# One decoder layer on one core: four small products are spread between feed-forward halves, a load is moved behind the last unit's transfers, and a ninth score tile gets its mask from ScalarE

## The chip, the cores and the metric

The kernel runs on 1 core of a Trainium2 chip. TensorE (PE in the profile, with its weight loads as PEld), VectorE (DVE), ScalarE (ACT), GpSimd (POOL) and SyncE (SP, which issues most DMAs) each run their own instruction stream and wait for one another through semaphores. The metric is the device time of one execution in microseconds (us); of timed runs the median is taken.

## The reference, cut to what matters

One pre-norm decoder layer on x of 32 rows (batch entries) by 256 positions by 256 features: a causal self-attention with latent projections and rotary positions, a cross-attention to `ctx_1024` with a mask, and a feed-forward net of 1024 hidden units with fp8 rounding.

```python
# x, ctx_1024: [32, 256, 256]; mask: [1, 1, 256, 256]
x = x + _L0_attn_ref(_layernorm(x), Wqa, Wqb, Wkva, Wkvb, Wout, bout)      # 16 heads of 16, 4 key heads, causal
x = x + _L0_xattn_ref(_layernorm(x), ctx, ctx, mask, wq, bq, wk, bk, wv, bv, wo, bo)
x = x + _L0_ffn_ref(_layernorm(x), w1, b1, w2, b2)                          # relu, fp8 (4, 3) hidden, 16-bit result

# inside _L0_attn_ref
q = (x @ Wqa @ Wqb).reshape(b, s, H, D)
kv = (x @ Wkva @ Wkvb).reshape(b, s, KVH, D, 2)
# inside _L0_xattn_ref
scores = jnp.einsum('bhqd,bhkd->bhqk', query, key_h) * scale
scores = jnp.where(mask == 0, -1e9, scores); attn = softmax(scores)
```

## The kernel before, in words

The 32 rows are taken two at a time in 16 groups. A body of the program handles one group: its self-attention, then the first half of its cross-attention. Three stages overlap across bodies: in the body of group i the cross-attention of group i-1 is finished at the start, its feed-forward net runs between the other work, and the self-attention queries, keys and values of group i+1 are made. Body 0 has no group before it and body 15 none after it; bodies 1 to 14 are a loop and alike. The order of instructions on each engine is written out by hand; PSUM banks are handed out by position in lists of users (`body_users`, line 47).

A loop body runs through these stages, with their names in the code:

- `attend(1)`: the second half of the cross-attention of the group before, 16 tiles (E2). ScalarE takes the exponentials (L780), VectorE takes the minimum of each tile with a bound that holds the mask (`bound`, L1051), except for tiles in `MASK_ADDED` (3 and 15), where TensorE adds the mask (L1417) instead. Four units of output leave PSUM through ScalarE (L773, `o_sb`). For each of them SP moves the heads to `inT` (L388) and the sums of the softmax to `sums2` (L390).
- S1: 12 tiles of self scores on TensorE (L1334 to L1349) whose row maxima VectorE takes (`row_max`, L1019). After tile 3 VectorE waits for the sums of all four units (`o2_moved`) and inverts them (L1184, `inverse`). SP then spreads the inverses (L397), and GpSimd multiplies (L547).
- `attend(0)`: 12 tiles of exponentials and of products with the values (E1).
- The middle: the out projection, transposes of normalised rows, the cross queries of the two rows of the group (`query2`, L1297, for b = 0 and b = 1), and the next group's `query1` (L1305, twice, a contraction over 64 rows), `key1` (L1311, 32 rows) and `value1` (L1321, 32 rows). Tiles h0, h1 and h2 of the feed-forward net (L1281, weights `w1`) are made here too, h1 and h2 in halves (`hidden_half`).
- S2: 16 tiles of cross scores (L1369) whose maxima VectorE takes. Three PSUM buffers go round (`CROSS_BUF`: score 0, score 1 and `o_pair`). ScalarE writes the mask into a buffer ahead of the product (`premask`, L828), except for the tiles in `PE_MASKED` (2 and 8), where TensorE adds it with two products (L1374). The rest of the hidden tiles (`hidden_part`, L1570) and the second feed-forward product (L1586) stand between the tiles, and ScalarE copies the hidden tiles out (`hidden`, L803 and L804).

ScalarE copies each small product out of PSUM: q0, q1 and k by `turn` (L687), the values by `values1` (L838). When q1 and k are out, SP swaps halves of them (`swap_pairs`, L422 and L423), between its transfers of cross queries for b = 0 and for b = 1 (`put_query2`, L380), and GpSimd applies the rotary tables (L568, L574). For each row the cross query is cut into three parts: ScalarE the first (L813) and second (L821), VectorE the rest (L1084) and the third (L1090). After the last group, `attend(END, 1, ...)` and the feed-forward net of group 15 run alone.

Of the kernel before, what the change touches and what calls it, by code (L numbers as in the profile page):

```python
# [21 lines left out]
HEADS, KV_HEADS, HD = 16, 4, 16  # L22
# [22 lines left out]
def body_users(prev, nxt):  # L45


    def p(*names):
        return list(names) if prev else []

    def n(*names):
        return list(names) if nxt else []

    attention = (["k2_0"] + p("m2T_1") + ["v2_0", "k2_1", "m1T_0", "v2_1"] + p("out2_0", "out2_1")
                 + ["m1T_1", "o1t0", "o1t1", "oT1_0", "o1t2"])
    middle = (["out1_0"] + p("xnT3_0", "xnT3_1") + ["o1t3"] + n("xnT1_0", "xnT1_1") + p("h0") + ["oT1_1"]
              + n("qa") + ["xnT2_0", "out1_1", "q2_0"] + n("q0", "k", "q1", "v_0", "v_1") + p("h1") + ["xnT2_1", "q2_1"]
              + p("h2"))
    scores = p("h3", "h4", "h5", "h6", "h7") + ["m2T_0"] + p("ffn0", "ffn1")
    return over(2, attention) + over(4, middle, 1) + over(2, scores)  # L60
# [65 lines left out]
def layer(nc, d):  # L126
# [9 lines left out]
    with ExitStack() as stack:  # L136
# [152 lines left out]
        CROSS_BUF = [0, 1, 2] * 4 + [0, 1, 0, 1]  # L289
        PE_MASKED = (2, 8)  # L290
        CROSS_USES = [CROSS_BUF.count(n) for n in range(3)]
# [13 lines left out]

        def bounded(a, t):


            added = (2, N1 - 1) if a == 0 else MASK_ADDED
            return t - sum(m < t for m in added) if t not in added else None  # L310
# [41 lines left out]
        def _(sp):  # L352
# [80 lines left out]
            def body(i, prev, nxt):  # L433
                st = BODY(i)
                if prev:
                    put_neg(st, 1, 1)
                    for n in range(1, 3):
                        put_part("q1", n, i)
                        put_part("k1", n, i)
                    for u in range(UNITS - 1):  # L440
                        put_outputs2(i - 1, u)
                if nxt:
                    sp.wait_ge(xn_ready[0], i + 1)
                    sp.wait_ge(x1b_ready, i + 1)
                    sp.dma_start(x_in[:, :, :], x_v[i + 1]).then_inc(x_loaded, 16)
                if prev:
                    put_outputs2(i - 1, UNITS - 1)
                    put_inverses2(i - 1)
                put_neg(st, 0, 0)
                put_part("k2", 0, i)  # L450
                put_neg(st, 0, 1)
                for n in range(1, 3):
                    put_part("k2", n, i)
                for b in range(GB):
                    for n in range(3):
                        put_query2(n, b, i)
                    if nxt and b == 0:
                        swap_pairs(st)
                if nxt:
                    sp.wait_ge(small_full[st.bank("v2_1")], st.this("v2_1"))  # L460
                    sp.dma_start(ctxT[:, :, :], ctx_v[i + 1]).then_inc(ctx_loaded, 16)
                put_neg(st, 1, 0)
                if nxt:
                    put_part("q1", 0, i + 1)
                    put_part("k1", 0, i + 1)
# [213 lines left out]
        def _(act):  # L679
# [208 lines left out]
            def body(i, prev, nxt):  # L888
# [29 lines left out]
                if nxt:  # L918
                    turn(st, "q0", q1f[:, 0, :])
                    turn(st, "k", k1f[:, :], rows=KV_HEADS * HD)  # L920
                query2_second(st, 0)
                if nxt:
                    turn(st, "q1", q1f[:, 1, :])
                    values1(st)
                turn_batch(st, "xnT2_1", 1, inT)
                premask(i, 0)
                if prev:
                    hidden(st, [1])
                query2_first(st, i, 1)
                query2_second(st, 1)  # L930
                premask(i, 1)
                if prev:
                    hidden(st, [2])
# [44 lines left out]
        def _(dve):  # L978
# [185 lines left out]
            def cross_bounds(st, g, i=None):  # L1164
                for t in range(N2):
                    if bounded(1, t) is not None:
                        bound(g, t)
# [83 lines left out]
        def _(pe):  # L1251
# [150 lines left out]
            def cross_shifted(g, t):  # L1402
# [5 lines left out]
                for c in range(2):  # L1408
                    for j in range(2):
# [3 lines left out]
                                        Q2[:, b, h, :], start=j == 0,  # L1413
                                        stop=bounded(1, t) is not None, skip_group_check=True)
                if bounded(1, t) is None:
                    for c in range(2):
# [4 lines left out]
            def times_v(st, a, g, t):  # L1421
# [4 lines left out]
                if s == 0:  # L1426
                    if positive(o_before):
                        pe.wait_ge(o_free[ob], o_before)
                    if a == 1 and u < 2:
                        pe.wait_ge(small_free[2 + ob], st.opened(2 + ob))  # L1430
                        n, before = cross_tile(g, 11)
                        pe.wait_ge(score_free[n], before + 1)
                m = bounded(a, t)
                if m is None:
# [191 lines left out]
            def body(i, prev, nxt):  # L1626
# [61 lines left out]
                if nxt:  # L1688
                    pe.wait_ge(small_free[st.bank("qa")], st.this("qa"))
                    query1(st, 0)  # L1690
                    key1(st)
                    query1(st, 1)
                    for r in range(2):
                        value1(st, r)
                if prev:
                    hidden_half(st, 1, 0)
                pe.wait_ge(xn_ready[1], GB * i + 2)
                turned_batch(st, "xnT2_1", 1, xn)
                if prev:
                    hidden_half(st, 1, 1)  # L1700
                batch_copied(st, "xnT2_1")
                query2(st, 1)
                if prev:
                    hidden_half(st, 2, 0)
                    hidden_half(st, 2, 1)

# [123 lines left out]
```

## Time and profile before

| what | value |
|---|---|
| median of 3 runs | 1722.83 us (1722.61 to 1724.03) |
| the profiled execution, its own time | 1731.51 us |
| its span in the trace | 1729.9 us |
| mean granted TensorE clock | 0.975 |
| busy: PE, DVE, ACT, POOL | 1624.3, 1202.4, 1112.9, 762.7 us |

Times in the trace count from the start of the span. A clock of 1.00 is the full granted clock of TensorE (2.4 GHz), 0.50 is the lower of the two levels (1.2 GHz). An entry such as `[0.40 <-ACT score L828]` says that the engine stood idle for 0.40 us ahead of the instruction, and what ended that. In the chain of waits each row is a start, a length and what the end of the execution depended on in that time; an instruction that stands in it at the same place in every body marks the length of a body.

### The profile page before, as it was taken

What the parts mean: (1) busy time and instruction counts of PE and PEld (TensorE: products, weight loads), DVE (VectorE), ACT (ScalarE), POOL (GpSimd) and SP (SyncE); (2) the same over time, 40 slices, a digit from 0 to 9 for tenths busy, and PEclk for the clock granted to TensorE, in tenths of its full rate; (3) what the DMA queues carried; (4) which work ended last, traced back from release to release, by engine and by line L of the source; (5) the groups of instructions that cost most, each with busy time, mean ns of one, the idle gap of its engine ahead of it and who ended that gap; (6) DMA issues with size and microseconds to landing.
All of it is one profiled execution on the core that took longest, in us unless ns stands there. A gap on an engine that the chain in (4) does not pass through costs nothing.

```text
span 1729.9 us, 33640 instructions
## 1 busy us (share of the span) xinstructions
PE 1624.3 (94%) x11886; PEld 983.3 (57%) x11886; DVE 1202.4 (70%) x1768; ACT 1112.9 (64%) x1733; POOL 762.7 (44%) x1010
## 2 busy tenths in 40 slices
PE   3979999999999999999999999999999999999988
PEld 1545555656556565555656556565655556565555
DVE  4567496685858769486775858678585866848583
ACT  4455685766668566675856568586666857667574
POOL 2351454643445553444554345465434546343410
PEclk9969999999999999999999999999999999999999
DMA  7455464664547456453754646366464646645420
GB/s 177 63 83 83 59 84 77 87 110 64 95 59 97 80 81 105 64 93 52 103 91 64 111 64 94 62 97 100 64 103 62 88 77 87 107 67 77 64 33 13
DMA packets 106238, 140.17 MB, mean 81 GB/s; under 512 B 12385, under 2 KB 74242, under 8 KB 105954
## 3 DMA queue, kind: packets, MB, share of 16 engines
q1 hardware_dynamic: 103090, 130.96, 50.9%
q0 software_dynamic: 2352, 8.26, 1.5%
q10 hardware_dynamic: 768, 0.57, 0.1%
q8 instruction: 18, 0.29, 0.1%
q14 instruction: 10, 0.08, 0.0%
HBM read 21.29 MB, written 8.39 MB: 17 GB/s over the span
## 4 chain that ended last, share of the span: by engine, by line
PE 65%; POOL 7%; DMA 7%; DVE 6%; issue 6%; ACT 6%; SPq 2%; POOLq 0%; ACTq 0%; DVEq 0%
PE o_pair L1450 12%; PE score L1411 8%; PE small L1570 5%; PE small L1281 4%; PE o_pair L1281 4%; DMA o<-inverse 4%; PE small L1297 3%; PE small L1586 3%; PE score L1369 3%; PE small L1536 3%; POOL P L606 2%; DMA sums<-o_sb 2%; DVE negmax L1019 2%; PE small L1463 2%; POOL rstd L502 2%
## 5 line engine op out<-in xcount | busy, mean ns | idle before, releaser
L1019 DVE TENSOR_REDUCE negmax<-score 128x4 f32<-128x1024 f32 (+1 forms) x384 | 456.7, 1215 | 58.9 <-PE score L1369 22.1
L780 ACT ACTIVATE P<-score 128x1024 f32<-128x1024 f32 x448 | 446.6, 1026 | 46.6 <-PE score L1388 13.0
L1051 DVE TENSOR_TENSOR P<-P,cross_bound 128x1024 f32<-128x1024 f32 x224 | 265.9, 1246 | 33.1 <-ACT P L780 32.1
L1450 PE MATMUL o_pair<-P,V 128*32 128x256 f32 (+1 forms) x4096 | 280.6, 363 | 7.8 <-POOL P L606 5.0
L828 ACT ACTIVATE score<-cross_q 128x1024 f32<-128x1024 bf16 x192 | 196.0, 1021 | 39.9 <-DVE negmax L1019 35.5
L1450 PEld LDWEIGHTS o_pair<-P,V 128*32 128x32 f32 x4096 | 87.9, 108 | 133.5 <-issue 79.7
L1570 PE MATMUL small<-xnT,w 128*128 128x256 f32 x600 | 157.9, 381 | 0.0
L1411 PE MATMUL score<-Q,K 99*128 99x256 bf16 x1024 | 156.0, 278 | 1.6 <-ACT P L780 1.1
L1369 PE MATMUL score<-K,Q 96*128 96x256 bf16 x768 | 121.1, 282 | 25.2 <-ACT score L828 22.5
L1411 PEld LDWEIGHTS score<-Q,K 99*128 99x128 bf16 x1024 | 83.8, 98 | 102.7 <-ACT P L780 72.9
L557 POOL TENSOR_TENSOR x<-x,ffn 128x1024 f32<-128x1024 f32 x15 | 32.9, 2192 | 247.0 <-DVE negmax L1019 247.0
L507 POOL TENSOR_TENSOR rstd<-vareps,minus_half 128x2 f32<-128x2 f32 x32 | 22.3, 696 | 236.1 <-DVE vareps L1000 236.1
L606 POOL TENSOR_SCALAR_AFFINE_SELECT P<-P 128x512 f32<-128x512 f32 (+1 forms) x160 | 121.6, 760 | 0.0
L1369 PEld LDWEIGHTS score<-K,Q 96*128 96x128 bf16 x768 | 72.1, 99 | 70.3 <-ACT score L828 38.9
L1570 PEld LDWEIGHTS small<-xnT,w 128*128 128x128 f32 x600 | 103.5, 191 | 13.5
L1084 DVE SCALAR_TENSOR_TENSOR q2f<-small,bq,q2p 128x256 f32<-128x256 f32 x64 | 28.0, 480 | 112.7 <-ACT q2p L813 112.7
L1334 PE MATMUL score<-K,Q 96*128 96x256 bf16 x512 | 79.5, 279 | 24.6 <-DVE negmax L1019 18.5
L773 ACT ACTIVATE o_sb<-o_pair 128x512 f32<-128x512 f32 x128 | 75.9, 593 | 40.9 <-PE o_pair L1450 40.9
L514 POOL TENSOR_TENSOR negrest<-negmax,negparts 128x32 f32<-128x32 f32 x64 | 15.4, 240 | 193.4 <-ACT negparts L739 193.4
L1039 DVE RECIPROCAL rsum<-small 128x16 f32<-128x16 f32 x63 | 16.2, 258 | 113.6 <-PE small L1463 113.6
L1334 PEld LDWEIGHTS score<-K,Q 96*128 96x128 bf16 x512 | 44.7, 99 | 74.4 <-DVE negmax L1019 35.5
L1019 DVE TENSOR_REDUCE negmax<-o_pair 128x4 f32<-128x1024 f32 x64 | 78.3, 1223 | 12.5 <-PE o_pair L1374 12.5
(202 smaller groups left out, 3154.7 us busy)
## 6 DMA issues: line engine op xcount, KB each, us to landing
K<-k2p SPq DMA_DIRECT2D x96, 256.0 KB, 6.2
Q<-q2p SPq DMA_DIRECT2D x192, 128.0 KB, 4.6
Q<-q1p SPq DMA_DIRECT2D x90, 256.0 KB, 6.1
x_in<-in_x SPq DMA_DIRECT2D x16, 512.0 KB, 4.0
ctxT<-in_ctx SPq DMA_DIRECT2D x16, 512.0 KB, 5.9
k2f<-q1f SPq DMA_DIRECT2D x32, 256.0 KB, 5.6
inT<-o_sb SPq DMA_DIRECT2D x60, 128.0 KB
o<-inverse SPq DMA_DIRECT2D x60, 128.0 KB
```

What stands on the lines that cost most here:

```text
L606: G.affine_select(out=p, in_=p, compare_op=ALU.is_ge, fill=0.0, base=0, pattern=[[0, heads], [1, 128]], channel_multiplier=-1).then_inc(pr ...
L773: A.activation(o_sb[:, u % 2, :], o_ps[b], ACT.Copy).then_inc(o_free[b], 1)
L780: A.activation(P[:, t % 4, :], score[b][:, :, :], ACT.Exp, scale=SCALE).then_inc(score_free[b], 1)
L828: A.activation(cross_bufs[n][:, :, :].rearrange("p c (j k) -> p (c j) k", j=2), cross_q[:, t // 4 % 2, :].unsqueeze(1).broadcast_to([128, ...
L1019: V.tensor_reduce(negmax[:, k, h:h + 1024 // w], s.rearrange("p (h w) -> p h w", w=w), AX.X, ALU.max, negate=True).then_inc(score_free[b], 1)
L1051: V.tensor_tensor(p, p, cross_bound[:, t % 2, :].unsqueeze(1).broadcast_to([128, 4, SEQ]), ALU.min).then_inc(probs_masked[1], 1)
L1281: last = T.matmul(bank[0:rows, :], w[:, c, cols], src[:, c, :], start=c == 0, stop=c == NC - 1)
L1334: T.matmul(score[n][:, j // 2, SEQ * (j % 2):SEQ * (j % 2) + SEQ], Q1[0:KROWS, 4 * s + j, SEQ * b + 128:SEQ * b + 256], K1[0:KROWS, s, SEQ ...
L1369: last = T.matmul(cross_bufs[n][:, c, SEQ * j:SEQ * j + SEQ], Q2[0:KROWS, b, h, 128 * (k % 2):128 * (k % 2) + 128], K2[0:KROWS, h, SEQ * b ...
L1411: last = T.matmul(score[n][:, c, SEQ * j:SEQ * j + SEQ], K2[:, h, SEQ * b + 128 * kb:SEQ * b + 128 * kb + 128], Q2[:, b, h, :], start=j == ...
L1450: last = T.matmul(o_ps[ob][32 * j:32 * j + 32, SEQ * gg + q0:SEQ * gg + SEQ], v, p, start=s == 0, stop=end, tile_position=(0, 32 * j), ski ...
L1570: last = T.matmul(bank[:, half], w1[:, c, 128 * t:128 * t + 128], xnT3[:, c, half], start=p == 0, stop=c == NC - 1, skip_group_check=True)
```

## The change

Four things change. Names of lines below are those of the kernel before.

1. In the middle of a body the small products of the next group no longer follow one another. `query1(0)` is followed by half of h1, `query1(1)` by the transposes of the second row, `key1` moves behind the second `query2`, and the two `value1` stand between the halves of h2. ScalarE's copies move with them, and the PSUM banks of the middle are handed out in the new order.
2. SP issues the load of the next rows `x_in` (L445) behind the transfers of the fourth unit, not between those of the third and the fourth.
3. `PE_MASKED` holds tile 2 only: the mask of cross tile 8 is copied by ScalarE.
4. In the last `attend(END, 1, ...)` alone, TensorE adds the mask of tiles 3, 7, 11 and 15, so that VectorE has 12 tiles to bound and not 14.

```diff
-              + n("qa") + ["xnT2_0", "out1_1", "q2_0"] + n("q0", "k", "q1", "v_0", "v_1") + p("h1") + ["xnT2_1", "q2_1"]
-              + p("h2"))
+              + n("qa") + ["xnT2_0", "out1_1", "q2_0"] + n("q0") + p("h1") + n("q1") + ["xnT2_1", "q2_1"]
+              + n("k") + p("h2") + n("v_0", "v_1"))
...
-        PE_MASKED = (2, 8)
+        PE_MASKED = (2,)
...
+            last = isinstance(g, int) and g == NG - 1
+            added = (2, N1 - 1) if a == 0 else range(3, N2, 4) if last else MASK_ADDED
...
-                    for u in range(UNITS - 1):
+                    for u in range(UNITS):
                         put_outputs2(i - 1, u)
                 if nxt:
                     sp.wait_ge(xn_ready[0], i + 1)
                     sp.wait_ge(x1b_ready, i + 1)
                     sp.dma_start(x_in[:, :, :], x_v[i + 1]).then_inc(x_loaded, 16)
                 if prev:
-                    put_outputs2(i - 1, UNITS - 1)
                     put_inverses2(i - 1)
...
                 if nxt:
                     turn(st, "q0", q1f[:, 0, :])
-                    turn(st, "k", k1f[:, :], rows=KV_HEADS * HD)
                 query2_second(st, 0)
                 if nxt:
                     turn(st, "q1", q1f[:, 1, :])
-                    values1(st)
                 turn_batch(st, "xnT2_1", 1, inT)
                 premask(i, 0)
                 if prev:
                     hidden(st, [1])
                 query2_first(st, i, 1)
+                if nxt:
+                    turn(st, "k", k1f[:, :], rows=KV_HEADS * HD)
                 query2_second(st, 1)
                 premask(i, 1)
+                if nxt:
+                    values1(st)
                 if prev:
                     hidden(st, [2])
...
                     query1(st, 0)
-                    key1(st)
+                if prev:
+                    hidden_half(st, 1, 0)
+                if nxt:
                     query1(st, 1)
-                    for r in range(2):
-                        value1(st, r)
-                if prev:
-                    hidden_half(st, 1, 0)
                 pe.wait_ge(xn_ready[1], GB * i + 2)
                 turned_batch(st, "xnT2_1", 1, xn)
                 if prev:
                     hidden_half(st, 1, 1)
                 batch_copied(st, "xnT2_1")
                 query2(st, 1)
+                if nxt:
+                    key1(st)
                 if prev:
                     hidden_half(st, 2, 0)
+                if nxt:
+                    for r in range(2):
+                        value1(st, r)
+                if prev:
                     hidden_half(st, 2, 1)
```

On TensorE, in the middle of a loop body, the kernel before has this after `query2(0)` (`wqb`, `wk1` and `wv1` are the weights of the small products, `w1` those of the feed-forward net, `ident` with `xn` is a transpose):

```order
L1305 MATMUL small1<-qaT,wqb 128x512
L1311 MATMUL o_pair<-qaT,wk1 64x512
L1305 MATMUL o_pair<-qaT,wqb 128x512
L1316 REGISTER_ALU
L1321 MATMUL small0<-wv1,qaT 128x64 x2
L1321 MATMUL small1<-wv1,qaT 128x64 x2
L1279 REGISTER_ALU
L1281 MATMUL o_pair<-xnT3,w1 128x512
L1474 MATMUL o_pair<-ident,xn 128x128 x4
L1281 MATMUL o_pair<-xnT3,w1 128x512
```

The changed kernel has this at the same place (its line numbers are two higher):

```order
L1307 MATMUL small1<-qaT,wqb 128x512
L1283 MATMUL o_pair<-xnT3,w1 128x512
L1307 MATMUL o_pair<-qaT,wqb 128x512
L1472 REGISTER_ALU
L1476 MATMUL small0<-ident,xn 128x128 x4
L1283 MATMUL o_pair<-xnT3,w1 128x512
L1492 REGISTER_ALU
L1299 MATMUL small1<-inT,wq2 128x256 x4
L1311 REGISTER_ALU
L1313 MATMUL o_pair<-qaT,wk1 64x512
L1283 MATMUL o_pair<-xnT3,w1 128x512
L1323 MATMUL small0<-wv1,qaT 128x64 x2
```

The second value product and the second half of h2 follow. The run of small products is broken up, and `query2(1)` (L1299 here) now comes ahead of the key and the values.

On SP, at the end of `attend(1)` in a loop body, the kernel before has this (`sums` is `sums2`):

```order
L388 DMA inT<-o_sb 64x2x256
L390 DMA sums<-o_sb 8x1x256
L445 ISA
L445 DMA x_in<-in_x 128x4x256
L388 DMA inT<-o_sb 64x2x256
L390 DMA sums<-o_sb 8x1x256
L397 DMA o<-inverse 128x1x256 x4
```

The changed kernel has this:

```order
L389 DMA inT<-o_sb 64x2x256
L391 DMA sums<-o_sb 8x1x256
L389 DMA inT<-o_sb 64x2x256
L391 DMA sums<-o_sb 8x1x256
L446 ISA
L446 DMA x_in<-in_x 128x4x256
L398 DMA o<-inverse 128x1x256 x4
```

The load of 512 KB has moved past the two transfers of the fourth unit and now stands right ahead of the inverses.

## Rows read from the trace of the kernel before

**Rows 1.** Chain of waits, bodies 1, 2, 7, 8 and 15: start, us, what.

```profile
158.36 0.07 DVE inverse L1184
...
263.42 1.75 DVE inverse L1184
...
776.32 1.75 DVE inverse L1184
...
877.15 1.75 DVE inverse L1184
...
1595.01 1.74 DVE inverse L1184
```

**Rows 2.** Busy time in stretches of two middles: window, length, engines, clock, DMA.

```profile
817.10:823.10 6.00, 6.00 (x24) 3.10 (x23) 4.07 (x12) 3.35 (x7) 0.71 (x2) 1.00 0.29 58
...
918.00:923.10 5.10, 5.10 (x17) 2.29 (x15) 3.39 (x12) 2.59 (x6) 0.69 (x1) 1.00 0.17 43
923.10:930.00 6.90, 6.90 (x19) 4.38 (x19) 0.68 (x1) 3.30 (x7) 2.77 (x4) 0.51 1.12 143
```

**Rows 3.** Chain of waits in the middle of body 7.

```profile
819.02 1.05 PE small L1305 x2
...
823.15 1.06 PE o_pair L1281 x2
...
824.65 0.86 PE o_pair L1281 x2
825.51 1.91 PE small L1297 x8
```

**Rows 4.** VectorE in order of time, bodies 3 and 7: start, us, instruction, idle.

```profile
419.40 2.48 DVE L1090 TENSOR_TENSOR q2p<-q2f,q2p 128x512 bf16<-128x512 f32 x1 [0.70 <-ACT q2p L821]
...
829.88 0.69 DVE L1090 TENSOR_TENSOR q2p<-q2f,q2p 128x512 bf16<-128x512 f32 x1 [0.70 <-ACT q2p L821]
830.49 2.35 DVE L1019 TENSOR_REDUCE negmax<-score 128x4 f32<-128x1024 f32 x2
```

**Rows 5.** GpSimd in order of time, the first rotary product, bodies 3 and 7.

```profile
418.98 2.35 POOL L568 TENSOR_TENSOR q1f<-q1f,cosq 128x1024 f32<-128x1024 f32 x1 [5.12 <-DMA k2f<-q1f]
...
830.98 2.35 POOL L568 TENSOR_TENSOR q1f<-q1f,cosq 128x1024 f32<-128x1024 f32 x1 [5.12 <-DMA k2f<-q1f]
```

**Rows 6.** Who waited for whom: us in total, times, longest.

```profile
DVE inverse L1184 <- DMA sums<-o_sb: 14.6, 15, 2.4
```

**Rows 7.** SP's issues at the end of `attend(1)`, body 8: start, us, DMA.

```profile
871.77 0.56 SPq L390 DMA_DIRECT2D sums<-o_sb  x1
872.60 0.42 SPq L445 DMA_DIRECT2D x_in<-in_x  x1
...
874.49 0.57 SPq L390 DMA_DIRECT2D sums<-o_sb  x1
```

**Rows 8.** VectorE in order of time, S1 of body 8.

```profile
877.15 1.74 DVE L1184 RECIPROCAL inverse<-sums 32x256 f32<-32x256 f32 x1 [0.87 <-DMA sums<-o_sb]
```

**Rows 9.** TensorE in order of time, S1 and S2.

```profile
828.95 0.60 PE L1369 MATMUL score<-K,Q 96*128 96x256 bf16 x4
...
830.82 0.61 PE L1369 MATMUL score<-K,Q 96*128 96x256 bf16 x4 [0.40 <-ACT score L828]
...
845.77 0.37 PE L1582 MATMUL small<-b2q,ones 1*128 1x512 f16 x1 [0.17 <-ACT hq L804]
...
880.02 0.61 PE L1334 MATMUL score<-K,Q 96*128 96x256 bf16 x4 [1.13 <-DVE negmax L1019]
```

**Rows 10.** Chain of waits, the mask of tile 8 on TensorE.

```profile
840.56 0.45 PE o_pair L1374 x2
```

**Rows 11.** ScalarE in order of time, the mask of tile 1, body 7.

```profile
829.75 1.01 ACT L828 ACTIVATE score<-cross_q 128x1024 f32<-128x1024 bf16 x1
```

**Rows 12.** Groups of instructions by line: busy, mean ns, idle before them.

```profile
L828 ACT ACTIVATE score<-cross_q 128x1024 f32<-128x1024 bf16 x192 | 196.0, 1021 | 39.9 <-DVE negmax L1019 35.5
```

**Rows 13.** TensorE in order of time, the last `attend`.

```profile
1680.59 0.85 PE L1450 MATMUL o_pair<-P,V 128*32 128x256 f32 x8 [1.76 <-DVE P L1051]
```

More of the change, by code:

```diff
@@ L304, in layer, with bounded @@
         BOUNDED = (N1 - 2, N2 - len(MASK_ADDED))
-        def bounded(a, t):
-            added = (2, N1 - 1) if a == 0 else MASK_ADDED
+        def bounded(a, t, g=None):
+            last = isinstance(g, int) and g == NG - 1
+            added = (2, N1 - 1) if a == 0 else range(3, N2, 4) if last else MASK_ADDED
             return t - sum(m < t for m in added) if t not in added else None
@@ L1165, in cross_bounds @@
                 for t in range(N2):
-                    if bounded(1, t) is not None:
+                    if bounded(1, t, g) is not None:
                         bound(g, t)
@@ L1413, in cross_shifted @@
                                         Q2[:, b, h, :], start=j == 0,
-                                        stop=bounded(1, t) is not None, skip_group_check=True)
-                if bounded(1, t) is None:
+                                        stop=bounded(1, t, g) is not None, skip_group_check=True)
+                if bounded(1, t, g) is None:
                     for c in range(2):
@@ L1432, in times_v @@
                         pe.wait_ge(score_free[n], before + 1)
-                m = bounded(a, t)
+                m = bounded(a, t, g)
                 if m is None:
@@ L1690, in body @@
                     query1(st, 0)
-                    key1(st)
-                    query1(st, 1)
-                    for r in range(2):
-                        value1(st, r)
                 if prev:
                     hidden_half(st, 1, 0)
+                if nxt:
+                    query1(st, 1)
                 pe.wait_ge(xn_ready[1], GB * i + 2)
```

## Prediction

> **What bounds the kernel now.** I read the chain of waits first, taking one instruction that stands in it in every body as a ruler. VectorE's inverse starts at 776.32 in body 7 and at 877.15 in body 8: a body of 100.83 us [rows 1]. From body 2 to body 15 it moves from 263.42 to 1595.01, which is 1331.59 us for 13 bodies. At 100.83 us each they would take 1310.8 us, so 20.8 us are excess. Bodies come in two lengths, and body 8, which follows, is a long one. Then I read the busy time by stretches, to see where a long body differs. In body 7 TensorE goes through the four small products at a clock of 1.00 and stays there. In body 8 it is busy for 5.10 of 5.10 us up to 923.10, and then has a clock of 0.51 for 6.9 us [rows 2]. What it did before the fall is that same run of small products, from 819.02 to 823.15 in body 7, 4.13 us without a full-width product [rows 3]. A stage is worth what its last wait is worth: in S1 that is VectorE, with TensorE idle for 1.13 us behind it [rows 9]; in S2 it is a three-way ring of TensorE, ScalarE and VectorE.
>
> **The change part by part, against the profiled execution of 1731.51 us.**
>
> *The small products (term A).* Nothing is removed, so the instructions cost TensorE what they did; only their company changes. After the change no two small products are neighbours, and the longest run without a full-width product is one query and four transposes, 1.05 and (from 824.21 to 824.65) 0.44 us, 1.5 in place of 4.13 [rows 3]. I take the fall of the clock in the middle to be gone. That gives back the 20.8 us of bodies 2 to 14. Body 1 lasts 158.36 to 263.42, 105.06 us, 4.23 above 100.83; of this 1.5 is its longer wait for the sums (2.4 against 0.87, below), and 2.7 is counted. A = 23.5 us. From below it is zero, if the clock falls as often as before; from above, 23.5 is all there is of it.
>
> The Trainium skill (TensorE: Matmul & The Clock Gate, section "HAM oscillation — how this bites in real kernels") puts a falling clock down to gaps in which TensorE sits idle between bursts. The trace disagrees here, since TensorE was busy for 5.10 of 5.10 us when the clock fell [rows 2]. By that rule alone the order of busy products changes nothing and A is zero: the first rival.
>
> A holds a second loss, which comes with the late TensorE. In body 3 VectorE's L1090 took 2.48 us, because GpSimd's rotary product had started 0.42 us before it; in body 7 the same instruction took 0.69 us and GpSimd began 1.10 us after it started [rows 4, 5]. The price of meeting is 1.79 us. Now the second `query2` comes ahead of the key and the values, so L1090 comes some 2 us earlier (the key and the values, which it no longer waits for: 4.13 less two queries of 1.05 [rows 3]). GpSimd's start stays, since it hangs on the swap of q1, which SP issues at about the same time as before. The margin grows from 1.1 to about 3 us.
>
> *The load behind the last unit (term B).* Before, `x_in` (512 KB) is issued at 872.60, ahead of the last sums at 874.49 [rows 7], and VectorE waits 0.87 us for these [rows 8]. All the waits of this kind are 14.6 us in 15 times, the longest 2.4 [rows 6]; without that one they are 0.87 on average. The sums of the unit before go out at 871.77 into a quiet queue, and I take the last ones to arrive as quickly once nothing stands ahead of them, which is before VectorE is ready for them. What is late next is TensorE, which now waits 1.13 us for VectorE just behind this place [rows 9], so 0.87 fits into that. The chain behind the inverse (SP's spreading, GpSimd's products, the sum that lets the exponentials start) starts earlier by the same 0.87. The load itself goes out about 2.5 us later (872.60 against 875.06, the end of the last issue [rows 7]). VectorE wants it after its inverse and eight more maxima at 1.2 us each [rows 4, 8], over 11 us on, which hides it; without that cover it would cost what it is late. B = 14 x 0.87 = 12.2 us for the 14 loop bodies, from below 0, if `x_in` now delays the inverses by as much as the sums gain.
>
> *The order of copies and the ninth mask (term C).* With L1090 about 2 us earlier, VectorE's first maximum no longer stands behind it at 830.49 but behind tile 0, which TensorE begins at 828.95 [rows 4, 9]. A full-width half behind a small product takes 1.06 us, behind others 0.86 [rows 3]; there are two more such places now, so tile 0 begins about 0.4 later, at 829.35, and the maximum at about 829.9, 0.6 earlier. TensorE's wait of 0.40 for the mask of tile 1 [rows 9] goes, since that copy (829.75 [rows 11]) comes over 1 us earlier. The third copy of the stage waits for the first maximum and so starts 0.6 earlier. Tile 8 costs TensorE 0.45 less [rows 10] and ScalarE one copy more, 1.01 us [rows 11]. TensorE waits at 845.77 for ScalarE's last hidden copy [rows 9], and that copy stands behind the new mask. But the masks on ScalarE wait for maxima 39.9 us in 16 bodies, 2.5 in each [rows 12], and a longer queue takes up such waits: I take about 1 of the 2.5 to stand ahead of that copy. From the front: 0.6 earlier, 1.0 of waits taken up, less 1.01, is about 0.55 per body. The upper bound is 0.85 (the copy costs nothing, and TensorE gets its 0.40 and 0.45), the lower one minus 0.6 (0.4 gained, the copy all on the path). I stay at 0.55, since the waits that can hide the copy are more than twice the copy. 14 x 0.55 = 7.7 us.
>
> The new queues that this makes: SP's swap of k waits for a copy that comes later, and the six query transfers for b = 1 stand behind it. That copy comes right after the first part of the query, which those transfers wait for anyway. They are due at tile 8, some 10 us later. Tile 2 on TensorE now waits for the copy of h2; that comes about 1.5 us ahead of it.
>
> *The last attention (term D).* TensorE gets two masks more, 0.45 each [rows 10]. That of tile 7 falls into its wait of 1.76 us for VectorE [rows 13], that of tile 11 may cost 0.45. VectorE is spared two tiles after that wait is over. Zero, between plus 0.5 and minus 2 (if the lower clock after that wait goes with it).
>
> Sum: 23.5 + 12.2 + 7.7 = 43.4 us. The profiled execution would take 1688.1; it lies 8.7 above the median, and I carry this offset through: 1722.8 - 43.4 = 1679.4 us. If the timed runs hold three long bodies fewer than the profiled one, A is smaller by 8.7 and the result 1688.
>
> **The rivals.**
>
> *The clock falls as before.* For it: the same products are still there, all within some 10 us. Against it: the clock of 1.00 in body 7, where only the position of the run in time differed. A goes: 1702.9.
>
> *ScalarE sets the pace of S2.* For it: TensorE already waits for its last hidden copy, and for its mask of tile 1 [rows 9]. Each body is 0.6 longer where it was to be 0.55 shorter: 14 x 1.15 = 16.1, and 1695.5.
>
> *The load delays the inverses.* For it: it stands right ahead of them in SP's order. Against it: SP is done with it at about 875.5, and the inverse takes 1.74 us from 876.3 on [rows 8]. B goes: 1691.6.
>
> *Slower: the mixed stretch runs at the lower clock in every body.* From the first query to the last half of h2 it is about 10 us long (four small products, four halves, the transposes and `query2`). If full-width products between small ones don't hold the clock, it may be low throughout, where now some bodies escape. Price: body 8 had 6.9 us at 0.51; at half speed 10 us cost about 4.9 us, 68.6 in 14 bodies. 1679.4 + 68.6 = 1748.0. It decides from the tenth body of the 14 on, where 43.4 + 3.4 are used up. Against it: in body 7 products of both kinds share the stretch after 820 and the clock held [rows 2].
>
> **How the numbers follow.** The forecast has 0.58, with a range of its own from 1666 to 1692. The clock as before has 0.12, ScalarE's pace 0.15, the delayed inverses 0.08, the slower case 0.05, and the clock as before together with ScalarE's pace 0.02 (1719.0). The predicted time is 1679. The range for 8 in 10 goes from 1664, where C is at its upper end and D and body 0 give some more, to 1704, which takes in the three smaller gains. What can be told from no change is 0.2%, 3.4 us. Faster: 0.58 + 0.12 + 0.15 + 0.08 = 0.93. Same: 0.02. Slower: 0.05.
>
> **What would show it.** A: a clock of 1.00 through the middle of every loop body, bodies of one length near 99.4 us, and no L1090 above 0.9 us. B: no wait of VectorE's inverse for the sums, and TensorE's 1.13 us at that place shorter. C: 240 copies by L828 in place of 224, no 0.40 us wait at tile 1, and the first product of the second feed-forward step sooner behind `query2(0)`. The forecast is wrong if stretches at 0.5 remain in the middles, if TensorE's waits for L828 grow in S2, or if VectorE's wait moves from the sums to another place of S1.

## The result: 1706.5 us, faster, but less than half of what was forecast

| what | before | after |
|---|---|---|
| median of the timed runs | 1723.43 us (1722.61, 1722.83, 1724.03, 2306.91) | 1706.52 us (1703.59 to 1707.25) |
| ratio | | 0.990, interval 0.9881 to 0.9920 |
| the profiled execution, its span | 1731.51, 1729.9 us | 1706.39, 1704.7 us |
| mean granted TensorE clock | 0.975 | 0.983 |

Without the one run of 2306.91 us the median before is the 1722.83 that the prediction started from. The median after lies 2.5 us above the end of the range, and 27 us above the predicted 1679. The ruler of [rows 1] gives, in the chain of waits of the kernel after (start, us, what):

```profile
152.79 1.75 DVE inverse L1186
255.67 1.75 DVE inverse L1186
...
762.26 1.75 DVE inverse L1186
863.58 1.75 DVE inverse L1186
...
1572.75 1.74 DVE inverse L1186
```

All bodies from 2 on now have one length, 101.3 us. Body 8 was a long one before; by stretches (window, length, engines, clock, DMA) it now reads:

```profile
863.58:964.90 101.32, 97.98 (x739) 59.01 (x738) 73.39 (x109) 69.13 (x108) 48.70 (x63) 1.00 0.56 84
```

The clock is 1.00 throughout, where [rows 2] had 0.51 for 6.9 us, and it stays there from 130 to 1676 us. So the large term came as forecast. But a body was to take 99.4 us, and takes 101.32: it is 0.49 longer than a body without a fall was before, 100.83.

TensorE shows where. These are the second cross query's start and the start of E2 (L1411, after: L1413) in body 7, of the kernel before:

```profile
817.13 1.24 PE L1297 MATMUL small<-inT,wq 128*128 128x256 f32 x5
...
851.32 1.22 PE L1411 MATMUL score<-Q,K 99*128 99x256 bf16 x8
```

And of the kernel after:

```profile
803.09 1.24 PE L1299 MATMUL small<-inT,wq 128*128 128x256 f32 x5
...
836.78 1.22 PE L1413 MATMUL score<-Q,K 99*128 99x256 bf16 x8
```

34.19 us have become 33.69: S2 did end 0.50 earlier, as term C wanted (0.55). The next rows are the start of E2 in time order: first of the kernel before, then of the one after. GpSimd (POOL) subtracts the first part of the row maxima (`negrest`, L514), ScalarE needs that for its next copy (L745) and stands in order, with the next exponential behind it; VectorE's `bound` (L1051, after: L1053) works on the first exponential.

```profile
851.78 1.15 POOL L596 TENSOR_TENSOR k1p<-k1f,k1p 64x512 bf16<-64x512 f32 x1
852.89 0.24 POOL L514 TENSOR_TENSOR negrest<-negmax,negparts 128x32 f32<-128x32 f32 x1
853.47 1.17 POOL L521 TENSOR_TENSOR negparts<-negrest,negparts 128x32 bf16<-128x32 f32 x1 [0.34 <-ACT negparts L745]
...
853.31 2.41 DVE L1051 TENSOR_TENSOR P<-P,cross_bound 128x1024 f32<-128x1024 f32 x2 [1.44 <-ACT P L780]
```

```profile
837.68 1.15 POOL L596 TENSOR_TENSOR k1p<-k1f,k1p 64x512 bf16<-64x512 f32 x1
838.80 1.30 POOL L514 TENSOR_TENSOR negrest<-negmax,negparts 128x32 f32<-128x32 f32 x1
...
838.77 1.23 DVE L1053 TENSOR_TENSOR P<-P,cross_bound 128x1024 f32<-128x1024 f32 x1 [1.44 <-ACT P L780]
...
840.13 0.23 ACT L745 ACTIVATE negparts<-negrest 128x32 bf16<-128x32 f32 x1 [1.39 <-POOL negrest L514]
...
841.33 0.61 PE L1413 MATMUL score<-Q,K 99*128 99x256 bf16 x4 [1.17 <-ACT P L780]
```

GpSimd comes to L514 only when it has cut the next group's queries and keys (L596), 35.76 us after the query before and 35.71 after the change: S2's gain did not move it. VectorE's bound did move with S2, from 36.18 to 35.68. So their order turned round. Before, L514 was 0.42 us ahead and took 0.24; after, it starts 0.03 us behind the bound and takes 1.30. ScalarE then waits 1.39 us and TensorE 1.17. The Trainium skill (SBUF — State Buffer, section "SBUF: two separate sides") describes the ports that VectorE and GpSimd share as an exclusive lock: whichever starts first has it for the whole instruction. The trace agrees: L514 ends 0.10 us after the bound's 1.23 are over. All 13 bodies from 2 on have this order. Over the whole execution the waits (us, times, longest) of the kernel after are:

```profile
ACT negparts L745 <- POOL negrest L514: 43.0, 49, 2.0
PE score L1413 <- ACT P L780: 18.0, 16, 1.6
...
DVE inverse L1186 <- DMA sums<-o_sb: 8.4, 15, 1.5
```

The first two were 18.7 and 1.1 us before. The third answers to [rows 6]: 14.6 has become 8.4 and not nothing. The rows behind it are SP's issues and VectorE's inverse in body 8 (to be read against [rows 7, 8]):

```profile
860.62 0.62 SPq L389 DMA_DIRECT2D inT<-o_sb  x1
861.29 0.55 SPq L391 DMA_DIRECT2D sums<-o_sb  x1
862.11 0.41 SPq L446 DMA_DIRECT2D x_in<-in_x  x1
...
863.58 1.74 DVE L1186 RECIPROCAL inverse<-sums 32x256 f32<-32x256 f32 x1 [0.49 <-DMA sums<-o_sb]
```

### The profile page after: what moved, and what is told of

Same layout as the page of the kernel before. It is cut to its first block, busy times and chain, and to the rows that moved or that the text cites. A ratio compares the mean times of both kernels' runs of the same rounds, so it can differ in the third digit from the quotient of the medians.

```text
span 1704.7 us, 33624 instructions
## 1 busy us (share of the span) xinstructions
PE 1596.7 (94%) x11858; PEld 959.6 (56%) x11858; DVE 1193.7 (70%) x1766; ACT 1125.3 (66%) x1749; POOL 761.8 (45%) x1010
## 4 chain that ended last, share of the span: by engine, by line
PE 57%; POOL 19%; DMA 8%; DVE 5%; issue 4%; ACT 4%; SPq 3%; POOLq 0%; ACTq 0%; DVEq 0%
PE o_pair L1452 12%; PE score L1413 7%; PE o_pair L1283 5%; PE small L1572 5%; DMA o<-inverse 4%; PE small L1299 3%; PE small L1538 3%; POOL P L606 2%; PE score L1371 2%; PE small L1283 2%; PE small L1465 2%; DMA sums<-o_sb 2%; ACT P L780 2%; POOL x L526 2%; POOL q1f L581 2%
## 5 line engine op out<-in xcount | busy, mean ns | idle before, releaser
L1053 DVE TENSOR_TENSOR P<-P,cross_bound 128x1024 f32<-128x1024 f32 x222 | 265.1, 1247 | 52.2 <-ACT P L780 51.9
L1413 PE MATMUL score<-Q,K 99*128 99x256 bf16 x1024 | 157.6, 277 | 18.5 <-ACT P L780 18.0
L1413 PEld LDWEIGHTS score<-Q,K 99*128 99x128 bf16 x1024 | 82.5, 98 | 122.4 <-ACT P L780 93.7
L514 POOL TENSOR_TENSOR negrest<-negmax,negparts 128x32 f32<-128x32 f32 x64 | 31.2, 488 | 157.8 <-ACT negparts L739 157.8
L1336 PE MATMUL score<-K,Q 96*128 96x256 bf16 x512 | 78.8, 277 | 18.5 <-DVE negmax L1021 12.2
L1283 PE MATMUL o_pair<-xnT,w 128*128 128x512 f32 x172 | 90.0, 618 | 0.0
```

What stands on the lines that cost most here:

```text
L1053: V.tensor_tensor(p, p, cross_bound[:, t % 2, :].unsqueeze(1).broadcast_to([128, 4, SEQ]), ALU.min).then_inc(probs_masked[1], 1)
L1283: last = T.matmul(bank[0:rows, :], w[:, c, cols], src[:, c, :], start=c == 0, stop=c == NC - 1)
L1336: T.matmul(score[n][:, j // 2, SEQ * (j % 2):SEQ * (j % 2) + SEQ], Q1[0:KROWS, 4 * s + j, SEQ * b + 128:SEQ * b + 256], K1[0:KROWS, s, SEQ ...
L1413: last = T.matmul(score[n][:, c, SEQ * j:SEQ * j + SEQ], K2[:, h, SEQ * b + 128 * kb:SEQ * b + 128 * kb + 128], Q2[:, b, h, :], start=j == ...
```

## The experiments

The theory after the first look: GpSimd's queue and its meeting with VectorE at the start of E2 eat what S2 gains, and half of the sums' wait is left because their own unit's heads stand ahead of them. The main rival: the ninth copy itself costs ScalarE what the bodies lost. Medians below are of runs in turn with the kernel before on the same chip (its medians there: 1726.8 for the first four, 1727.7 for the next, 1726.9 for the last); ratios are to it. These medians lie some 4 us above the 1722.83 of the first comparison, so between rounds ratios and bodies tell more than times. "Body" is the usual length of a loop body from 2 on, from the chain.

**Part 1 alone (small products and copies).**

```diff
-        PE_MASKED = (2,)
+        PE_MASKED = (2, 8)
...
-            last = isinstance(g, int) and g == NG - 1
+            last = False
...
-                    for u in range(UNITS):
+                    for u in range(UNITS - 1):
...
+                    put_outputs2(i - 1, UNITS - 1)
```

> Part 1 of the change alone. Theory (the changed kernel lost in the start of E2 what it won in S2, since the remainder of the second row's maxima, L514, stands in GpSimd's queue behind the cutting of the next queries and keys): no stretch at a clock of 0.50 in the loop bodies; S2 ends as late after query2(0) as before, so L514 is not waited for and all bodies are near 100.9 us long; about 1700 us. Rival 1 (the mask copy of tile 8 on ScalarE itself costs its 1.0 us in each body): bodies of 100.3, about 1692. Rival 2 (the run of small products is not what lowers the clock): bodies of 103.7 remain, about 1723.

1702.65 us, ratio 0.9857 (0.9831 to 0.9883); no fall of the clock in the middle of a loop body (one of 3.4 us is left at 156.48, near the start of body 1), all bodies from 2 on from 100.4 to 101.2, mostly 100.7 to 100.8. This part alone does at least as well as the whole change: parts 2 to 4 together gave nothing.

**Part 2 alone (the load).** The kernel before with SP's load behind the fourth unit.

```diff
-                    for u in range(UNITS - 1):
+                    for u in range(UNITS):
...
-                    put_outputs2(i - 1, UNITS - 1)
```

> Part 2 alone. Theory: the last sums are late for two reasons, the load ahead of them and the 128 KB of heads of their own unit; only the first goes, so the wait of the inverse falls from 0.87 to 0.49 us a body, and the long bodies with the low clock remain: 14 x 0.38 = 5 us less than before, about 1718. Rival (the load was the only reason): the wait is gone, 14 x 0.87 = 12 us less, about 1711.

1720.62 us, ratio 0.9951 (0.9931 to 0.9971). Its chain holds both lengths:

```profile
978.27 1.75 DVE inverse L1183
1078.74 1.75 DVE inverse L1183
1182.34 1.75 DVE inverse L1183
```

100.47, which is 0.36 less than before, and then 103.60: the load is worth about 0.37 a body and doesn't touch the clock, which falls in the middle of seven of the bodies 2 to 14, as it did before.

**The ninth mask back on TensorE.**

```diff
-        PE_MASKED = (2,)
+        PE_MASKED = (2, 8)
```

> The changed kernel with tile 8's mask on TensorE again. Theory: S2 ends 0.4 to 0.5 us later, VectorE's first bound of E2 no longer meets L514 on GpSimd, ScalarE's wait for L514 (1.39) is nearly gone and bodies are 100.5 us long: 14 x 0.8 = 11 less, about 1695. Rival 1 (the copy costs its ScalarE time): 14 x 1.0, about 1692, with ScalarE's wait for L514 as long as with the copy.

1695.72 us, ratio 0.9813 (0.9788 to 0.9838), body 100.37. Undoing part 3 gives 0.95 per body. The start of E2 shows by what:

```profile
833.86 0.24 POOL L514 TENSOR_TENSOR negrest<-negmax,negparts 128x32 f32<-128x32 f32 x1
...
834.26 2.41 DVE L1053 TENSOR_TENSOR P<-P,cross_bound 128x1024 f32<-128x1024 f32 x2 [1.44 <-ACT P L780]
```

VectorE comes 0.40 behind GpSimd again, and L514 takes 0.24. That fits both the theory and the rival; the next run parts them.

**The subtraction taken from GpSimd**, the ninth copy staying on ScalarE.

```diff
-                cut_rest(1, i, 1)
...
+                blocks = slice(NBLK // GB, NBLK)
+                dve.wait_ge(neg_step[1], NEG_STEPS * (GB * g + 1) + 1)
+                V.tensor_tensor(negrest[:, blocks, :], negmax[:, blocks, :], negparts[1][:, blocks, 0:HEADS],
+                                ALU.subtract).then_inc(neg_step[1], 1)
```

> The changed kernel with the remainder of the second row's maxima (L514 for b = 1 of the cross scores) computed by VectorE ahead of its first bound, not by GpSimd; the ninth copy stays on ScalarE. Theory: ScalarE's wait of 1.39 and TensorE's wait of 1.17 at the start of E2 go, bodies are 100.1 us long, 14 x 1.2 = 17 less, about 1690. Rival 1 (the copy itself costs): no change, 1706.

1691.0 us, ratio 0.9796 (0.9768 to 0.9824), body 100.19 (1.13 less). The copy is still there and the loss is gone, so the rival falls. VectorE's own subtraction now meets GpSimd's cut of the keys and takes 1.07, but the bound right behind it starts all the same:

```profile
830.14 1.07 DVE L1168 TENSOR_TENSOR negrest<-negmax,negparts 128x32 f32<-128x32 f32 x1 [0.47 <-ACT negparts L738]
831.14 1.21 DVE L1052 TENSOR_TENSOR P<-P,cross_bound 128x1024 f32<-128x1024 f32 x1
```

**One more addition on GpSimd**, ahead of the cut of the keys' third part; and the same with the subtraction on VectorE.

```diff
+                    G.tensor_tensor(k1s[:, :], k1s[:, :], k1s[:, :], ALU.add)
```

> The changed kernel with one more addition on GpSimd (some 1.2 us, its result not used) ahead of the cutting of the third part of the new keys k1, so that the subtraction at the start of E2 (negrest, L514) comes later by that much. It changes k1's residual numbers, so its output is not the reference's. Theory (GpSimd's queue ahead of that subtraction sets the start of E2 in every body): each body gets longer by 1.0 to 1.2 us, to about 102.4, and the time rises by some 16 us, to about 1722. Rival 1 (the late subtraction is only seen beside another cause, such as ScalarE's ninth copy): the body grows by less than 0.4, the time stays below 1712. Rival 2 (the two engines' meeting alone costs, 1.30 for 0.24, and not the queue): the subtraction now comes after VectorE's bound, takes 0.24, and the body grows by 0.2 or nothing.

> The same added operation on GpSimd, in the kernel whose second negrest subtraction is made by VectorE at the start of E2's bounds (1691.0 without the addition). It changes k1's residual numbers as well. Theory (GpSimd is on the path only through that subtraction): the body stays at 100.2 and the time at about 1691. Rival 1 (GpSimd's length of work before E2 also reaches the path in another way, by the rotary products, the masks or the stacking of k1): the body gets longer by up to 1.2 us, the time up to 1708.

With the subtraction on GpSimd: 1722.12 us, ratio 0.9972 (0.9958 to 0.9985), body 102.09, and three of 103.6 and the first of 105.27, in which the clock fell (last section). With it on VectorE: 1694.56 us, ratio 0.9813 (0.9794 to 0.9833), body 100.33. GpSimd's work reaches the path almost only through that one subtraction (0.77 a body with it, 0.14 without). The size of the first was off: 0.77 a body and not 1.0 to 1.2, and the time of 1722 was reached only with the help of the clock's falls. Its rows show two meetings in a row, in which VectorE's bound first waits for the cut and then L514 for the bound:

```profile
437.65 1.14 POOL L596 TENSOR_TENSOR k1p<-k1f,k1p 64x512 bf16<-64x512 f32 x1
438.76 1.22 POOL L514 TENSOR_TENSOR negrest<-negmax,negparts 128x32 f32<-128x32 f32 x1
...
437.88 2.00 DVE L1054 TENSOR_TENSOR P<-P,cross_bound 128x1024 f32<-128x1024 f32 x1 [1.44 <-ACT P L781]
```

**The sums ahead of their heads**, and the same together with the subtraction on VectorE.

```diff
+                sp.dma_start(sums2[8 * u:8 * u + 8, :], o_sb[1:128:32, u % 2, :]).then_inc(o2_moved[u % 2], 16)
                 sp.dma_start(inT[64 * gp:64 * gp + 64, :, SEQ * b:SEQ * b + SEQ],
...
-                sp.dma_start(sums2[8 * u:8 * u + 8, :], o_sb[1:128:32, u % 2, :]).then_inc(o2_moved[u % 2], 16)
```

> The changed kernel, with each unit's sums of outputs sent ahead of its 128 KB of heads in SyncE's row. Theory (the sums come late to VectorE's inverse because their own unit's heads stand ahead of them, 2.20 us to land, and the rest of that wait, 0.49 us per body, lies on the path): the wait falls to about 0.1 or none, each loop body gets 0.4 us shorter, about 101.32 to 100.9, and the time falls by some 6 us, to about 1700. Rival 1 (the wait is hidden, since the next body waits at its E2 for GpSimd anyway): the wait goes, the body stays at 101.3 and the time at 1706. Rival 2 (the sums are late by their own landing, and not by the queue): the wait stays at 0.49 and the time at 1706.

> Both repairs in one: the changed kernel with the second negrest subtraction on VectorE and the sums sent ahead of their unit's heads. Theory: the two waits lie one behind the other and add, bodies of about 99.75 us, time about 1684. Rival 1 (one hides the other): the better of the two alone, about 1691. Rival 2 (with the start of E2 released another wait takes the place): 1688 or more, with a wait near the inverse or at E2 that grew by as much.

1708.91 us (ratio 0.9891, 0.9873 to 0.9910), body 101.78; together 1697.56 us (0.9828, 0.9808 to 0.9849), body 100.67. Both bodies got 0.46 to 0.48 longer, against every theory. The row of the inverse says why:

```profile
866.25 1.74 DVE L1186 RECIPROCAL inverse<-sums 32x256 f32<-32x256 f32 x1 [0.96 <-DMA inT<-o_sb]
```

One semaphore counts both transfers, and VectorE waits for the sum. Whichever goes second sets the inverse, and the 128 KB of heads are a worse second than the 8 KB of sums: VectorE waits 0.96 us for them, where it waited 0.49.

**The sums first and counted by themselves**; the same with the subtraction on VectorE; and that with the ninth mask back on TensorE.

```diff
+        sums_moved = [sem(f"sums_moved{n}") for n in range(2)]
...
+                sp.dma_start(sums2[8 * u:8 * u + 8, :], o_sb[1:128:32, u % 2, :]).then_inc(sums_moved[u % 2], 16)
...
-                sp.dma_start(sums2[8 * u:8 * u + 8, :], o_sb[1:128:32, u % 2, :]).then_inc(o2_moved[u % 2], 16)
...
-                            dve.wait_ge(o2_moved[n], 32 * (UNITS // 2) * i)
+                            dve.wait_ge(sums_moved[n], 16 * (UNITS // 2) * i)
```

GpSimd's wait for the heads counts these alone now, and ScalarE, before it fills `o_sb` again, waits for both counts.

> The changed kernel with the sums of each unit sent ahead of its heads and counted by a semaphore of their own, so that VectorE's inverse waits for the 8 KB of sums and not for the 128 KB of heads as well. Theory (the inverse waits for the second of the two transfers that SyncE issues 0.6 us apart and counts as one; when only the order was turned, the heads were the second and the wait grew from 0.56 to 0.96 per body, and the body by 0.46): the wait falls to 0.1 or none, and each loop body gets 0.4 to 0.55 us shorter, from 101.32 to about 100.85, the time about 1700. Rival 1 (the landing itself, not the other transfer, makes the sums late): the wait stays near 0.5 and the time at 1706. Rival 2 (the wait goes, and what follows it waits for GpSimd's products of the whole sums instead): the body stays at 101.3 and the time at 1706.

> The same, in the kernel whose second negrest subtraction is made by VectorE (1691.0 without it). Theory: the two waits lie one behind the other, so their removals add: bodies of 99.6 to 99.8 us, time about 1684. Rival 1 (another wait takes the place of the inverse's): the body stays at 100.2, the time at 1691.

> The last one with the ninth cross tile's mask put back on TensorE. Theory (with GpSimd off the path at E2, ScalarE's copy of the ninth mask gains its share of S2 as forecast): the body gets 0.3 to 0.5 us longer than without this, about 100.1 to 100.2, the time 5 to 8 us longer, about 1690. Rival (the ninth copy is worth nothing, or costs, also when GpSimd doesn't stand behind it): the body is the same or shorter, the time 1684 or less.

Alone: 1694.81 us, ratio 0.9821 (0.9799 to 0.9843), more than forecast. The inverse's wait is gone. In the trace the last sums of a body now land 1.70 us after their issue (452.09 to 453.79), with nothing of their unit ahead; behind the heads it was 2.20. The chain shows two lengths of body at one clock of 1.00:

```profile
354.84 1.74 DVE inverse L1188
454.47 1.74 DVE inverse L1188
554.12 1.74 DVE inverse L1188
654.86 1.74 DVE inverse L1188
```

99.63, 99.65, then 100.74. The start of E2 in the first and in the third of these:

```profile
431.33 0.24 POOL L515 TENSOR_TENSOR negrest<-negmax,negparts 128x32 f32<-128x32 f32 x1
...
431.33 2.67 DVE L1055 TENSOR_TENSOR P<-P,cross_bound 128x1024 f32<-128x1024 f32 x2 [1.44 <-ACT P L782]
...
431.60 0.23 ACT L746 ACTIVATE negparts<-negrest 128x32 bf16<-128x32 f32 x1 [0.30 <-POOL negrest L515]
...
630.64 1.32 POOL L515 TENSOR_TENSOR negrest<-negmax,negparts 128x32 f32<-128x32 f32 x1
...
630.63 1.22 DVE L1055 TENSOR_TENSOR P<-P,cross_bound 128x1024 f32<-128x1024 f32 x1 [1.44 <-ACT P L782]
```

They start within 0.01 us of each other; who got in first is read from the lengths, 0.24 or 1.32 for GpSimd's subtraction. Of the bodies 2 to 13, the six in which GpSimd gets in first take 99.63 to 99.65, the six in which VectorE does 100.72 to 100.74: the meeting costs 1.09, inside one kernel, with all else alike. The same two lengths stand in the run with the sums ahead of their heads (100.69 in two bodies, 101.78 in the others).

With the subtraction on VectorE: 1683.58 us, ratio 0.9750 (0.9729 to 0.9772), every body from 2 on 99.62 to 99.66. This beats both kernels, and it is the version to keep. With the mask back on TensorE: 1685.30 us, ratio 0.9762 (0.9740 to 0.9784), body 99.91. So the ninth copy, with GpSimd off the path, is worth 0.27 per body, a little under the 0.3 expected; the two times differ by less than their scatter.

**The last attention's masks as before (part 4 undone).**

```diff
-            last = isinstance(g, int) and g == NG - 1
+            last = False
```

> The changed kernel with the last attention's masks added as before the change (its fourth part undone). The end, from the last inverse to the end of the span, was 134.89 us before and 131.95 after. Theory (this part is worth nothing, since those stages wait for VectorE's maxima and ScalarE): the end stays at 132 and the time at 1706; the 2.9 us come from the clock, which was granted another way there. Rival 1 (the part gives the 2.9 us): the end is 134.9, the time 1709. Rival 2 (it costs, as the added bounds fill VectorE): the end and the time are 1 to 2 us shorter.

1705.45 us (1701.81 to 1707.31), ratio 0.9880 (0.9859 to 0.9901): no difference from 1706.52 that can be told. From the last inverse to the end of the span it took 132.7 us, 132.0 with the part. But that stretch takes 132.0 to 133.9 us in the runs that hold the part, so such a difference can't be told from nothing. In the three bodies where GpSimd happened to be first a body took 100.24, elsewhere 101.3.

## Why the prediction was wrong, step by step

| term | forecast | found, in the profiled executions |
|---|---|---|
| A, the clock in the middles | 23.5 | 23.5: 20.8 in bodies 2 to 14, 2.7 in body 1 (there with a second fall, outside the middle) |
| B, the sums | 12.2 | 14 x 0.38 = 5.3 |
| C, S2 | 7.7 | 14 x 0.21 = 3.0 (100.83 less 0.38, less 100.24) |
| the meeting at E2 | not seen | minus 14 x 1.08 = minus 15.1 (101.32 less 100.24) |
| D | 0 | the end 2.9 shorter, not shown to come from part 4 |
| body 0 | 0 | 5.6 (158.36 to 152.79) |
| sum | 43.4 | 25.2 (spans 1729.9 to 1704.7) |

The 100.24 is the body of the changed kernel in which GpSimd gets in first, from the run with part 4 undone; the rows of S2 and of the meeting are differences to it.

*A was right.* Part 1 alone takes the falls out of the middles, the load alone leaves them, and no run that holds part 1 has one there. Before, each of the seven falls of bodies 2 to 14 came 46 to 47 us behind the inverse with TensorE busy for all of the 7 us ahead of it, as in bodies 3 and 5 (columns as in [rows 2]):

```profile
404.10:411.10 7.00, 7.00 (x29) 4.00 (x27) 4.07 (x12) 3.49 (x8) 0.71 (x2) 1.00 0.25 50
608.90:615.90 7.00, 7.00 (x28) 4.01 (x27) 4.07 (x12) 3.54 (x8) 0.99 (x2) 1.00 0.30 54
```

So a wait of TensorE is not what brought them. That the company of the small products is the reason fits this; which of the moves does it, and whether the copies and banks that moved with them have a share, was not tested. The forecast's second half of A held too. VectorE's third query part (L1092), which had lasted up to 2.48 us [rows 4], now has its minimum, median and longest at 692, 693 and 693 ns, and in body 7 GpSimd's rotary product starts 3.09 us after it (813.88 and 816.97), as the margin of "about 3 us" said. Most of the 5.6 us of body 0 came with part 1 too: the inverse of body 1 starts at 153.59 with it alone, at 158.21 with the load alone, at 158.36 before. By what they came, and by what the end got 2.9 us shorter, stays open.

*B was mis-sized.* The step that failed: "I take the last ones to arrive as quickly once nothing stands ahead of them". Something did, the unit's own heads (2.20 us from issue to landing behind them, 1.70 without), and a count that takes in both. The last body of the kernel before loads no `x_in`, and its chain row could have told:

```profile
1592.74 2.18 DMA sums<-o_sb
```

2.18 us without the load, 2.57 with it in body 8, 2.20 after the change: the load was worth 0.38, not 0.87. That a gain here "fits into" TensorE's wait behind it was right, though: that wait went from 1.13 to 0.75 in body 8. The wait of 0.49 that was left passes to the body about one to one, in both directions: plus 0.46 when the heads became the second (the wait grew by 0.47), and about 0.6 less (100.24 to 99.64) when the sums were counted alone.

*C was right up to the end of S2 and wrong behind it.* The third mask copy of the stage started 0.42 us earlier behind the query (14.61 before, 14.19 after; 0.6 was forecast). From there to ScalarE's last hidden copy it took 13.13 us with one mask copy more, and 13.21 before, so the waits did take up the copy. TensorE ended S2 these 0.50 earlier, so the chance of 0.15 for ScalarE's pace went to something that didn't happen. The step that failed is "From the front: 0.6 earlier, 1.0 of waits taken up, less 1.01, is about 0.55 per body": it ends at S2 and doesn't ask what is late next. There GpSimd is. Its queue alone takes 0.3 of the 0.5 (ScalarE's wait at 431.60 above, where GpSimd goes first); and the meeting takes 1.08 more. With the subtraction on VectorE the body is 100.19, just 0.05 below the 100.24 with GpSimd first: VectorE's own is held up by the cut of the keys, so nearly all of that run's gain is the meeting's. The result is the 0.49 by which the body grew: minus 0.38 (B), minus 0.21, plus 1.08. The price of such a meeting stood in the prediction (1.79 for L1090), and so did what decides it, the order of two starts. It was looked for at the one place where the change took it away, not at the place where the change might bring it about; there the margin was 0.42 in the trace of before, and a gain of 0.50 was forecast.

*The offset.* Carrying 8.7 us through was wrong. The profiled execution after lies 0.1 from its median. In 42 timed runs the kernel before took 1721.9 to 1735.5 us, a spread of nearly five times the 2.9 us that a long body takes more. That its profiled execution held more long bodies than the median is likely but not shown: the timed runs have no trace, and their mean granted clocks don't sort them (0.970 at 1722.85 us, 0.975 at 1730.86). The case in which the timed runs hold three long bodies fewer, with 1688, was in the text and fits in size. Of the 27 us by which the prediction missed, 18 are the terms and 9 this.

*The slower rival* (the mixed stretch at the lower clock in every body) didn't happen. Its price was also too low: a stretch of 10 us at full clock takes 10 us more at half of it, not 4.9. With both waits removed the body is 99.64 and the time 1683.6, near the 99.4 and 1679 of the forecast: the gain of the bodies was there, and was handed back at two places behind it. That the times are near, too, is partly luck: the gains at the start and the end, which no term had, make up for the offset.

## What to carry to other kernels

When a stage is made to end earlier, follow the gain to the next place where an engine waits, and list what stands there in a queue that did not move. Where VectorE and GpSimd both work on two operands near one time, write down which starts first and by how much: if the gain is larger than that margin, the order turns, and a short instruction on the path may wait for a long one off it. For a wait on a transfer, look what the semaphore counts, and find the body in which the suspected neighbour is absent.

## What was not expected of the hardware

Two engines that start within 0.01 us of each other split one kernel's bodies into two lengths, 99.64 and 100.73 us, at one clock.

And there are two kinds of fall of the granted clock here. In the middles of the kernel before it fell with TensorE busy throughout. With the one extra addition on GpSimd there were four falls to 0.50, in bodies 1, 2, 7 and 12, in a kernel whose TensorE has the same instructions in the same order as the changed kernel, which has none there; bodies 2, 7 and 12 took 1.5 us longer for it. But these stand elsewhere, at the start of E2, right behind a wait of TensorE of 1.94 to 2.44 us for the exponential (1.17 in body 7 of the changed kernel). Body 7, the wait, and then by stretches (window, length, engines, clock, DMA):

```profile
849.58 1.04 PE L1414 MATMUL score<-Q,K 99*128 99x256 bf16 x4 [1.95 <-ACT P L781]
...
842.60:849.60 7.00, 5.04 (x34) 3.13 (x32) 3.74 (x4) 3.71 (x8) 5.99 (x7) 1.00 0.93 96
849.60:853.00 3.40, 3.40 (x18) 1.50 (x19) 3.07 (x3) 2.69 (x4) 0.00 (x0) 0.50 0.00 0
```

In bodies 3 to 6 and 8 to 11 waits of 1.94 to 1.96 us pass without a fall. So a wait that another engine makes longer may cost twice, by itself and by the clock behind it, and not in every body.
